# Two graph-attention layers: second-layer logits formed in PSUM, one-bank hand-overs, packed loads

**Profile.** How to read it: one execution, slowest core, us unless ns; L and a number is a source line. 1 busy time by engine, 2 the same in 40 slices (tenths; PEclk the granted TensorE clock), 3 DMA queues, 4 the chain that set the end, 5 groups by cost and what they waited for, 6 DMA issues and landing times.

```text
span 171.4 us, 3256 instructions; the slowest of 8 cores (164.6 to 171.4 us)
## 1 busy us (share of the span) xinstructions
PE 131.3 (77%) x1272; PEld 118.2 (69%) x1272; DVE 121.1 (71%) x224; ACT 78.3 (46%) x142; POOL 64.0 (37%) x68
## 2 busy tenths in 40 slices
PE   6696079999999887998997899996677399983000
PEld 6595079998999867997984897875466378773000
DVE  0650544969446927966469968996999996789982
ACT  3554381653512532257418217865856641660400
POOL 8600459659999333220021150303022362043210
PEclk9999957999999999999999699999999955899755
DMA  4887999400000000000000100000011000002022
GB/s 120 215 197 168 278 331 288 168 4 0 6 0 6 2 0 4 0 0 9 18 0 0 27 0 0 4 11 11 11 51 58 0 0 0 4 2 92 0 92 92
DMA packets 9315, 9.72 MB, mean 57 GB/s; under 512 B 1154, under 2 KB 9156, under 8 KB 9300
## 3 DMA queue, kind: packets, MB, share of 16 engines
q1 hardware_dynamic: 9300, 9.52, 19.0%
HBM read 7.74 MB, written 1.77 MB: 55 GB/s over the span
## 4 chain that ended last, share of the span: by engine, by line
PE 36%; DVE 25%; POOL 15%; issue 7%; DMA 6%; ACT 4%; SPq 4%; POOLq 0%; DVEq 0%; ACTq 0%
PE pair L1004 10%; PE pair L1005 9%; PE pair L1006 9%; DMA adj<-adj_heads 6%; DVE z L823 5%; POOL x_token L377 4%; PE pair L1021 3%; PE pair L1148 2%; DVE z L851 2%; SPq L252 2%; DVE stats L842 2%; DVE a L799 2%; POOL s L371 2%; POOL s L367 2%; DVE a L794 2%
## 5 line engine op out<-in xcount | busy, mean ns | idle before, releaser
L399 POOL TENSOR_TENSOR a<-a,max 128x768 f32<-128x768 f32 x8 | 12.7, 1592 | 31.7 <-DVE max L804 31.7
L1004 PE MATMUL pair<-wv_hi,xh 128*128 128x384 f32 x24 | 9.3, 389 | 7.0 <-DVE wv_lo L685 7.0
L823 DVE TENSOR_TENSOR z<-pair,rec 64x192 f32<-64x192 f32 x32 | 11.4, 355 | 0.9
L1004 PE MATMUL pair<-xh,wq_hi 128*128 128x256 f32 x36 | 10.5, 293 | 1.8 <-DVE wq_lo L681 1.8
L1004 PE MATMUL pair<-wf_hi,ch 128*128 128x384 f32 x24 | 9.0, 374 | 2.6 <-DVE cl L758 2.6
L508 ACT ACTIVATE h_ones<-h 64x768 f32<-64x768 f32 x8 | 6.9, 861 | 8.0 <-DVE h L732 5.6
L534 ACT ACTIVATE a<-a 128x768 f32<-128x768 f32 x8 | 6.7, 841 | 8.0 <-POOL a L399 8.0
L409 POOL TENSOR_TENSOR variance<-moments,eps_last 128x2 f32<-128x2 f32 x4 | 1.0, 251 | 24.9 <-DVE moments L847 24.9
L1004 PEld LDWEIGHTS pair<-wv_hi,xh 128*128 128x128 f32 x24 | 5.3, 222 | 7.2 <-DVE wv_lo L685 7.2
L1004 PE MATMUL pair<-hw_hi,xh 128*128 128x384 f32 x24 | 10.2, 425 | 0.0
L1005 PE MATMUL pair<-xl,wq_hi 128*128 128x256 f32 x36 | 10.1, 281 | 0.0
(11 more groups left out here) (129 smaller groups left out, 447.6 us busy)
## 6 DMA issues: line engine op xcount, KB each, us to landing
x<-x_feat SPq DMA_DIRECT2D x4, 384.0 KB, 10.2
x_token<-x_tok SPq DMA_DIRECT2D x4, 384.0 KB, 11.3
out<-z SPq DMA_DIRECT2D x4, 384.0 KB, 2.5
a<-wq SPq DMA_DIRECT2D x3, 192.0 KB, 5.8
a<-wk SPq DMA_DIRECT2D x3, 192.0 KB, 6.1
p1T<-wv SPq DMA_DIRECT2D x1, 576.0 KB, 8.7
h_ones<-wf SPq DMA_DIRECT2D x1, 576.0 KB, 10.5
h_ones<-w SPq DMA_DIRECT2D x1, 576.0 KB, 10.6
```

Source lines behind the costliest of these rows:

```text
L399: pool.tensor_tensor(a1_blocks(c, part), a1_blocks(c, part), over_nodes(max1_blocks(c, part), OWN // 2), ALU.subtract).then_inc(s_sub1, 1)
L823: dve.tensor_tensor(z[c % 2][half_of(b), g, :].rearrange("p (s h e) -> p s h e", h=2, e=DH1)[:, :, half, :], averages(c, g)[half_of(half), ...
L1004: pe.matmul(out_ap, lh, rh, start=(bias is None and k == 0), stop=False)
```

**Timings so far.**

| | before |
|---|---|
| median of 3 runs | 172.1 us |
| span of the profiled execution (slowest core, 5) | 171.4 us |
| spans of the eight cores | 164.6 to 171.4 us |
| TensorE products busy, share, instructions | 131.3 us, 77%, 1272 |
| VectorE busy | 121.1 us, 71%, 224 |
| ScalarE busy | 78.3 us, 46%, 142 |
| GpSimd busy | 64.0 us, 37%, 68 |
| DMA | 9.72 MB; 9156 of 9315 packets under 2 KB |
| chain that ended last | PE 36%, DVE 25%, POOL 15%, issue 7%, DMA 6%, ACT 4% |

**Reference program.**

```python
def gnn0(x, ...):                                    # 6 heads of 64
    q, k, v = heads(x @ Wq + bq), heads(x @ Wk + bk), heads(x @ Wv + bv)
    s = q @ k.T / sqrt(64) + where(adj, 0, -9e15)
    return (softmax(s) @ v) @ Wf + bf
def gnn1(x, ...):                                    # 12 heads of 32
    h = einsum('bnd,ade->bane', x, W); th = tanh(h)
    attn = th @ w_src + swapaxes(th @ w_dst, 2, 3)   # a source term + a destination term
    attn = where(attn >= 0, attn, 0.2 * attn)
    attn = softmax(where(~adj, -999.0, attn))
    out = elu(attn @ h + b)
    gate = sigmoid(x @ H_w.T + H_b)
    return gate * out + (1 - gate) * x
x = layernorm(x + gnn0(x))
x = layernorm(x + gnn1(x))
```

**Change tried.**

- Logits: a transposed tanh tile, multiplied with source and destination weights replicated over 64 columns, adds both terms in PSUM, with 72 products of 32 rows per chunk and one bank per head row r; the DRAM exchange goes. ScalarE reads each bank with one Prelu.
- PSUM is handed over by single banks; most steps take one group or graph at a time.
- One edge picture [P, chunk, 128] serves both layers; first-layer biases are made by one ScalarE pass, missing edges by one VectorE pass.
- Averages use four quarters of the array with 33 columns; VectorE reads them with three instructions per chunk instead of eight.
- elu is max(z+1, min(exp(z), 1)): one ScalarE pass instead of two; the 1 is kept in b1 and taken out of x1.
- Inputs are packed by the host so that a partition's load is contiguous; wq and wk come together by column piece; bias rows are replicated by a product instead of a broadcast load. The first q and k products use the unsplit float32 operands.
- All engine orders are new, and some splits change engine.

```diff
+            sp.dma_start(rows_raw, rows).then_inc(s_rows_in, 16)
             load_x(0)
-            for m in range(PIECES):
-                load_piece("wq", m)
-                load_piece("wk", m)
-            sp.dma_start(cols[:, :], columns).then_inc(s_cols_in, 16)
-            load_weight("wv")
-            load_rows(slice(0, 1), s_bv_in)
-            sp.dma_start(bias_raw, gate_rows).then_inc(s_gate_bias_in, 16)
-            load_x(1)
-            sp.dma_start(adj[:, :], adj_heads).then_inc(s_adj_in, 16)
-            load_x(2)
-            load_weight("wf")
-            load_x(3)
-            load_weight("w1")
-            load_rows(slice(1, 3), s_b1_bf_in)
...
-            exchange_out(0)
-            exchange_in(0)
...
+            load_qk(0)
+            load_qk(1)
+            load_qk(2)
+            load_x(1)
+            load_weight("wv", wv)
+            sp.dma_start(adj[:, :, :], edges).then_inc(s_adj_in, 16)
+            load_weight("wf", wf)
+            load_x(2)
+            load_x(3)
+            load_weight("w1", w1)
...
+            for c in range(CHUNKS):
+                store(c, 0)
+                store(c, 1)
...
+            def edge_biases():                                   # ScalarE
+                act.wait_ge(s_adj_in, 16)
+                act.activation(edge_bias[:, :, :].rearrange("p c n -> p (c n)"), adj[:, :, :].rearrange("p c n -> p (c n)"),
+                               ACT.Copy, bias=-NEG, scale=NEG).then_inc(s_edge_bias, 1)
...
+            def h_copy(c, g):
+                if c >= 1:
+                    act.wait_ge(s_ht, 2 * (c - 1) + g + 1)
+                act.wait_ge(s_h, 2 * c + g + 1)
+                act.activation(h[:, g, :], bank("h", c, g)[:, 0:D], ACT.Copy).then_inc(s_h_copy, 1)
...
+            def leaky(c, r):
+                if c >= 2:
+                    act.wait_ge(s_t1, R1 * (c - 2) + r + 1)
+                act.wait_ge(s_logit, c + 1)
+                act.activation(a1[c % 2][:, r, :], bank("logits", c, r)[:, 0:D], ACT.Prelu, alpha=ALPHA).then_inc(s_lrelu, 1)
...
+            def exp_of(c, b):
+                act.wait_ge(s_avg, 3 * c + 2 * b + 1)
+                act.activation(el[c][:, b, :], z[c][:, b, :], ACT.Exp, bias=minus_one[:, :]).then_inc(s_el, 1)
...
+            def columns():                                       # VectorE
+                dve.wait_ge(s_qk_in[0], 16)
+                dve.tensor_copy(src_w[:, :, :], src_col.unsqueeze(2).broadcast_to([P, KT, N])).then_inc(s_term_w, 1)
+                dve.tensor_copy(dst_w[:, :, :], dst_col.unsqueeze(2).broadcast_to([P, KT, N])).then_inc(s_term_w, 1)
...
+            def h_out(c, g):
...
+                dve.wait_ge(s_h_copy, 2 * c + g + 1)
+                dve.tensor_tensor(hv[c % 2][:, g, :, 0:DH1], by_head(bank("h", c, g)[:, 0:D]), by_head(b1_rep), ALU.add).then_inc(s_h_sb, 1)
...
+            def average(c, g):
...
+                if g == 0:
+                    dve.tensor_tensor(by_head(z[c][:, 0, :]), heads(bank("pv1", c, 0))[:, :, 0:DH1],
+                                      rec1[c][:, 0, :].unsqueeze(2).broadcast_to([P, H1, DH1]), ALU.mult).then_inc(s_avg, 1)
+                else:
+                    for b in range(2):
+                        dve.tensor_tensor(by_head(z[c][half_of(b), 1, :]), heads(bank("pv1", c, 1))[half_of(1 - b), :, 0:DH1],
+                                          rec1[c][half_of(1 - b), 1, :].unsqueeze(2).broadcast_to([N, H1, DH1]), ALU.mult).then_inc(s_avg, 1)
+            def elu(c, b):
+                dve.wait_ge(s_el, 2 * c + b + 1)
+                dve.scalar_tensor_tensor(z[c][:, b, :], el[c][:, b, :], 1.0, z[c][:, b, :], ALU.min, ALU.max).then_inc(s_elu, 1)
...
+            def replicate(i, *readers):                          # TensorE
...
+                pe.matmul(bank("rep", 0, i)[:, 0:D], ones[0:1, :], rows_raw[:, i, :], start=True, stop=True).then_inc(s_rep, 1)
+            def qk_whole(c, m, *readers):
...
+                pe.wait_ge(s_x_in[c], 16)
+                pe.wait_ge(s_qk_in[m], 16)
...
+                for i in range(2):
+                    for k in range(KT):
+                        mm = pe.matmul(to[:, i * C:(i + 1) * C], w_whole[:, i, k, :], x_whole[:, k, :], start=(k == 0), stop=(k == KT - 1))
+                mm.then_inc(s_qk, 1)
...
+            def logits(c, *readers):
...
+                for f in range(KT):
+                    for g in range(G):
+                        for r in range(R1):
+                            pe.matmul(bank("logits", c, r)[half_of(g), piece(f)], dst_w[rows_of(r), f, :], thT[rows_of(r), f, piece(g)],
+                                      start=(f == 0), stop=False, skip_group_check=True)
+                for f in range(KT):
+                    for b in range(2):
+                        for g in range(G):
+                            for r in range(R1):
+                                t = slice(g * P + b * N, g * P + (b + 1) * N)
+                                mm = pe.matmul(bank("logits", c, r)[half_of(g), f * P + b * N:f * P + (b + 1) * N], thT[rows_of(r), f, t],
+                                               src_w[rows_of(r), f, :], start=False, stop=True, skip_group_check=True)
+                mm.then_inc(s_logit, 1)
...
+            def averages1(c, *readers):
...
+                for r in range(R1):
+                    for f in range(KT):
+                        a = f * R1 + r
+                        for g in range(G):
+                            for b in range(2):
+                                mm = pe.matmul(heads(bank("pv1", c, g))[half_of(b ^ g), a, :], p1T[half_of(b), r, f, half_of(g)],
+                                               hv[c % 2][half_of(b), g, a, :], start=True, stop=True)
+                mm.then_inc(s_pv1, 1)
```

More of the change, by code:

```diff
@@ L4, with graph_attention_pair @@
 from contextlib import ExitStack
-def graph_attention_pair(nc, x_tok, x_feat, adj_heads, adj_nodes, columns, rows, gate_rows, wq, wk, wv, wf, w1, hw_t, out):
+def graph_attention_pair(nc, x_feat, x_tok, edges, first, wqk, rows, wv, wf, w1, hw, out):
     F32, F32R, U8 = mybir.dt.float32, mybir.dt.float32r, mybir.dt.uint8
@@ L91, in graph_attention_pair @@
-        bv_rep, b1_rep, bf_rep = (replicated[:, i, :] for i in range(rows.shape[0]))
-        masked_val = sb("masked_val", [P, 1])
+        ones_r = sb("ones_r", [P, P], F32R)
+        gate_bias = sb("gate_bias", [P, D], F32R)
+        replicated = sb("replicated", [P, 3, D])
+        bv_rep, b1_rep, bf_rep = (replicated[:, i, :] for i in range(3))
+        minus_one, masked_val = sb("minus_one", [P, 1]), sb("masked_val", [P, 1])
         power = sb("power", [P, G])
         eps_first, eps_last = sb("eps_first", [P, G]), sb("eps_last", [P, G])
+        src_w, dst_w = sb("src_w", [P, KT, N]), sb("dst_w", [P, KT, N])
@@ L123, in graph_attention_pair @@
[L123 to L140, removed]
@@ L173, in graph_attention_pair @@
[L173 to L177, removed]
+        hv_all = sb("hv", [P, 2, G, H1, E1])
+        hv = [hv_all[:, i, :, :, :] for i in range(2)]
@@ new lines, in graph_attention_pair @@
+        h = sb("h", [P, G, D])
+        thT = sb("thT", [P, KT, C])
+        a1_and_cols = sb("a1_and_cols", [P, 2 * R1 * KT * P + first.shape[1] - 2 * D])
+        a1 = [a1_and_cols[:, i * R1 * KT * P:(i + 1) * R1 * KT * P].rearrange("p (r n) -> p r n", n=KT * P) for i in range(2)]
+        max1_of = per(CHUNKS, "max1_", [P, H1 * 2])
+        p1T = sb("p1T", [P, R1, KT, P])
+        rec1 = per(CHUNKS, "rec1_", [P, 2, H1])
+        z_and_el = sb("z_and_el", [P, 4, 2, D])
+        z = [z_and_el[:, 0, :, :], z_and_el[:, 1, :, :]] + [t[:, :, :].rearrange("p f t -> p (f t)").rearrange("p (b n) -> p b n", n=D) for t in qT]
@@ new lines, in graph_attention_pair @@
+        el = [z_and_el[:, 2, :, :], z_and_el[:, 3, :, :]] + [t[:, :, :].rearrange("p f t -> p (f t)").rearrange("p (b n) -> p b n", n=D) for t in kT]
+        stats = [per(CHUNKS, f"stats{layer}_", [P, G, 6]) for layer in range(2)]
+        moments = [per(CHUNKS, f"moments{layer}_", [P, G, 2]) for layer in range(2)]
+        variance = [per(CHUNKS, f"variance{layer}_", [P, G]) for layer in range(2)]
+        rstd = [per(CHUNKS, f"rstd{layer}_", [P, G]) for layer in range(2)]
+        shift = per(CHUNKS, "shift", [P, G])
@@ L178, in graph_attention_pair, with bank @@
+        s_u = [sem(f"s_u{c}") for c in range(CHUNKS)]
+        s_res = sem("s_res")
         s_out = [sem(f"s_out{c}") for c in range(CHUNKS)]
         CONSTS = 6
[L181 to L184 removed]
+        SPLIT_LAST = CHUNKS - 1
+        def bank(name, c, i):
+            return psum[BANK[name][c][i]]
         def piece(m):
             return slice(m * P, (m + 1) * P)
[L189 to L190 removed]
@@ L254, in load_weight @@
-            def load_weight(n):
-                sp.dma_start(raw(n), sources[n].rearrange("(k p) n -> p k n", p=P)).then_inc(s_weight_in[n], 16)
-            def load_rows(which, loaded):
```

(188 more changed lines are left out.)

1245 lines of the change are left out of this document (596 added, 649 removed), and 8 rows, old and new, of the table BANK.

**After the run.** Run time went down by 13.9%.

The rewritten kernel takes 148.0 us (147.52 to 148.52, 4 runs) beside 172.3 us before: ratio 0.8605, 95% interval 0.8553 to 0.8658, 24.2 us less. The forecast was 156 us, range 148 to 166: the side is right, the size is short by 8 us, and the measured time lies at the very edge of the range.

The account below looks back on a forecast made before the run. It took TensorE to be held by loads early and VectorE to bind from 110 us on. From 172.1 us it took 11 (VectorE), 2 (averages), 3 (start) and 3 (tail), and added 3 (waits, clock): 156 us, range 148 to 166.

Parts of the forecast that it names:

- VectorE binds the second layer before: From 110 us on VectorE binds; about 18 us come off it, some 14 in the second layer, perhaps 11 on the path.
- Hand-overs: PSUM banks passed between engines: named only within the slower case, as adding waits; no gain in the sum.
- Averages: Second layer: 32 VectorE instructions (11.4 us) become 12 of 0.5 us; TensorE's halved columns gain some 2 us.
- Logits: TensorE: 72 small products per chunk replace three term and four logit products, at about even cost.
- The rival in which they take over 4 us per chunk: Logits: 72 products with fresh weight loads do not overlap, hand-overs add waits: 176 us; slower by over 1% given 0.07.
- The start: Load-bound first stage: no split before the first products and merged loads in larger packets save perhaps 3 us.
- The tail: After the last averages, 24 us before: some 3 us less through shorter averages and stores leaving by halves.
- What is taken back: Across the kernel: waits for ScalarE and a throttled clock add 3 us to the sum.

**Why the prediction had the right side and too small a size.**

**Main cause of the measured outcome.** The kernel went from 172.3 to 148.0 us because TensorE, which has nearly the same work to do, waits far less: its idle time fell by 18.5 us (40.1 to 21.6), its busy time by 6.2. Two causes of this were tested, each from one side. VectorE stopped setting the pace of the second layer: with its leaky maximum alone taken from the kernel before (7.6 us busy), the time fell by 6.5 us, to 165.9. And the finer hand-overs keep TensorE fed: with the rewritten kernel's readers made to wait for both groups or halves again, the time rose by 12.1 us (159.6 to 171.8, one chip), half of it by the first averages. These are not shares of one sum: each was measured beside the other changes of its kernel, and fine hand-overs alone in the old order were not run. Nor does either explain the start, where 8.5 of the 18.5 us of idle time went: in the old order packing alone was worth 3 us, and moving two waits for loads brought nothing clear; what in the new order makes its start 6.5 us shorter was not tested.

**VectorE binds the second layer before: right.** The prediction counted 18 us off VectorE and 11 us of it on the path. VectorE lost 22.6 us (121.1 to 98.5). Taking away the leaky maximum alone brought 6.5 us for 7.6, and giving it and the averages' small pieces back to the rewritten kernel cost 3.4 to 6 us for 10.1; so what the 11 us came to in all was not measured. Part of the 6.5 us is one step that the sum did not have: with a shorter wait for VectorE, TensorE's clock stayed at 2.4 GHz, and the same products between the first and the last averages took 34.3 instead of 38.7 us. Where relief lies matters as much as its size: a mere reordering that let the early edge-bias and missing-edge passes run faster took 7.1 us from VectorE's busy time on the slowest core (121.1 to 114.0) in the first 41 us, and the time did not change clearly (ratio 0.9927, 0.9843 to 1.0011).

**Hand-overs: the term the sum left out.** The prediction named the bank hand-overs only as a risk that might add waits. Between the end of v of chunk 0 and the first averages TensorE idled 5.8 us before and 0.5 us after, and coarse waits in the new order cost 12 us. This is the step that failed most: the profile before showed such waits one by one (2.6 us for the low half of the context, 2.4 us for the tanh, 3.8 us for the exponentials), and they were not summed. After, they are 0.4, 0.7 and 0.3 us. The last of them belongs to VectorE too: it fell to 1.9 us when only the maxima went.

**Averages: right on VectorE, wrong on TensorE.** Forecast 12 VectorE instructions of 0.5 us; they take 0.54 to 0.56 us, 6.6 us in all for 11.4. On TensorE 2 us were forecast from halved columns, over 192 products. These are 192 records of 96 products, and the change makes 192 products of them: each has half the columns, their number is doubled, so the columns in all are the same (96 times 66, 192 times 33). The four sets went from 7.3 to 6.4 us busy, because one of them ran at the lower clock before (2.42 us); a set at full clock took 1.62 us before and takes 1.60 us now.

**Logits: right, if a little dear.** The 72 small products per chunk overlap: 0.9 us for the destination and 1.1 us for the source terms of a chunk, 9.3 us busy in all, beside 7.1 us for the terms and logits before, which the forecast had as about even. The rival in which they take over 4 us per chunk did not come about. The Trainium skill, page TensorEngine Tiling (Array Packing), Key Properties, says that different tiles can execute loads of weights and products in parallel; the products of 32 rows by 64 columns, 72 in about 2 us, agree.

**The start: right in size for its lever, wrong as a sum.** It forecast some 3 us from packed loads and unsplit first products. Packing alone gave the old kernel 3 us (ratio 0.9823). The first products did not come earlier: 8.81 us before, 9.61 us after, behind 20 warm-up products instead of 12. Removing the 7.0 us wait for wv, the row that the term rested on, gave nothing: VectorE had stood at the edge load (6.9 us), but once its order was mended ScalarE stood at the load of hw for 5.5 us, and with both mended the time was still the old one (ratio 1.0013, 0.9942 to 1.0083): v of chunk 0 started 3.5 us earlier in the mean of the cores, the first averages 1.1 us. The rest was lost between them, 3.2 us of it on the slowest core as a new wait of the first scores for ScalarE's k. The rewritten kernel passes the end of v of chunk 0 6.5 us earlier. Its own packing is worth nothing there (159.6 against 159.9 us).

**The tail: wrong.** It forecast 3 us less of a tail of 24 us. The tail was misread: the averages that end at 147.6 us are chunk 2's, behind which the chain goes on at 147.66 us; chunk 3's end at 156.3 us, so the tail was 15.1 us. After the change it is 17.6 us, 2.5 us longer, since three of the eight gate products now come behind the last averages and VectorE has 14.5 us of work left there instead of 10.8 us. TensorE's work as a whole ends at 134.6 us instead of 156.3.

**What is taken back: the wrong sign.** It set 3 us for waits for ScalarE and a throttled clock. The granted clock rose from 0.91 to 0.96. Before, v of chunk 0 ran at the lower clock level, 1.2 GHz, behind its 7.0 us pause: its products of 384 columns start 0.32 us apart, where they stand 0.17 us apart at 2.4 GHz. So did most of chunk 3's product with Wf from 95.8 to 99.2 us, behind a pause of 1.5 us, and the gates and averages from 137.6 to 147.6 us, behind a pause of 3.8 us. After, v of chunk 0 runs at 0.17 us, and one such stretch is left, with a granted clock of 0.50 from 116 to 118 us, behind a pause of 2.2 us. This outweighs TensorE's 6.2 us less of busy time: the groups with hw, wv and wf, the same products in both kernels, fell by 7.4 us, from 82.5 to 75.1 us (28.6, 27.3, 26.6 to 26.0, 24.7, 24.4).

**How far the sum was luck.** That 156 us fell on the right side of the result is owed to VectorE's term. That it fell within 8 us is in part luck: the hand-overs were left out of the sum and the start was set too low (3 us for 6.5), while the tail was forecast 3 us shorter and came out 2.5 us longer, TensorE's 2 us for the averages were not there, and these errors point in opposite directions.

**What to carry to other kernels.**

Ask of the stage that binds last what a change takes from its engine; a wait of 7 us at the start can be worth nothing if other waits stand close behind it, and work of the same size in the binding stage was worth nearly its full length here (6.5 us for 7.6). Sum the short waits between engines too: where many steps hand over in both directions, waits of 1 to 4 us each can add up to more than the one long wait that heads the list. A short wait can also cost more than its length, where TensorE's clock falls behind it. Measure a kernel with a dense TensorE more than once and on more than one chip before its gain is quoted: here it was 14% in one series of runs and 7% in another.

**What the runs showed of the hardware that was not expected.**

**A third clock, in one series of runs.** Measured again beside its variants, all on one chip, most of the rewritten kernel's cores fell to a granted clock of 0.81, near neither level of 1.2 nor 2.4 GHz, from about 14 us on and stayed there; products of 384 columns took 368 instead of 336 ns and averages 1.81 instead of 1.60 us. The whole kernel took 159.6 us there and 148.0 us when it was first measured, where no core did this (0.957 to 0.975 in four runs); whether the chip or the time makes the difference no run shows. The kernel before, whose TensorE pauses more, stayed between 0.88 and 0.95 on nearly all cores of the same chip. The Trainium skill, page TensorE: Matmul & The Clock Gate, Part 1, describes a peak-current limiter which holds the clock at 13/16; 13/16 is 0.8125, and the records agree with that figure. It says that the limiter takes the whole die; here cores 2 and 3 ran at 0.965 and 0.971 beside cores 0 and 1 at 0.815 and 0.805, in one run, so by this measurement it is not always the whole die. In every run where only some cores of a die were at the low clock, they were a pair: 0 and 1, 2 and 3, 4 and 5, or 6 and 7. That the low clock has this cause was not tested.

**VectorE beside GpSimd.** The same edge-bias pass of 128x256 took from 279 to 2441 ns in the kernel before, and from 288 to 297 ns once it was moved by 3 us. First the kernel before, then the one with the wv split ahead:

```profile
L714 DVE TENSOR_SCALAR bias_m<-adj x4: 279/1095/2441, 19.0 to 39.7; 128x256 f32<-128x256 uint8 x4
```

```profile
L714 DVE TENSOR_SCALAR bias_m<-adj x4: 288/292/297, 15.8 to 40.7; 128x256 f32<-128x256 uint8 x4
```

GpSimd subtracted x from 18.94 us for 1.80 us while the slow pair ran from 19.00 to 21.10 us; in the other run the pair ran at 15.84 us, 0.7 us before GpSimd began. Within the kernel before itself the third pass, at 30.17 us with GpSimd idle, took 0.29 us, and the fourth, at 39.67 us with GpSimd at work from 38.75 us on, took 2.44 us: it ended at 42.1 us, as GpSimd's next pass did (41.96 us). So most of the 4.8 us that the prediction counted as the cost of the edge biases was time spent beside GpSimd. The one missing-edges pass of 128x512, at 14.5 us with GpSimd idle, took 427 ns, where four passes of half that width took 1200 ns each before, and 290 ns each in the run with the wv split ahead, with GpSimd idle too. The Trainium skill, page GPSIMD Engine Reference, section Specifications, says that GpSimd's SBUF interfaces are shared with VectorE and names contention with VectorE instructions in a two-port mode or with two SBUF inputs; the 2441 against 297 ns agree with contention, and which mode the pass ran in no run shows.
